# Expert tiles of a mixture-of-experts layer worked in pairs

**Profile.** The page is one execution under the profiler, slowest core; times in us unless marked ns, Lnnn a source line. Parts: engine busy times, 40 slices in busy tenths (PEclk is TensorE's granted clock), DMA queues, the critical chain, the costliest instruction groups (busy, mean ns, idle before and its releaser), DMA issues.

```text
span 3234.9 us, 93615 instructions
## 1 busy us (share of the span) xinstructions
PE 2929.8 (91%) x29668; PEld 1643.8 (51%) x29668; DVE 2637.9 (82%) x9722; ACT 2993.0 (93%) x8616; POOL 2051.3 (63%) x5434
## 2 busy tenths in 40 slices
PE   7899999999999989999999998999999999899875
PEld 3344444444555445555555544555555555455654
DVE  8677777777788788889889888889888988888765
ACT  3899999999999999999999999999999999999444
POOL 5577777776565476667656566667645755455367
PEclk9899999999999999999999999999999999999888
DMA  5433334333444444444453433354443443145565
GB/s 162 125 103 108 109 99 131 97 111 94 125 122 118 109 114 114 136 118 124 130 152 113 137 105 97 104 147 124 134 142 95 125 110 109 53 138 162 167 203 170
DMA packets 273807, 399.34 MB, mean 123 GB/s; under 512 B 57509, under 2 KB 173229, under 8 KB 273312
## 3 DMA queue, kind: packets, MB, share of 16 engines
q1 hardware_dynamic: 258064, 354.96, 37.8%
q0 software_dynamic: 14976, 37.34, 3.9%
q10 hardware_dynamic: 272, 1.05, 0.1%
HBM read 289.38 MB, written 104.40 MB: 122 GB/s over the span
## 4 chain that ended last, share of the span: by engine, by line
PE 22%; ACT 13%; DVE 8%; issue 7%; DMA 2%; POOL 2%; SPq 2%; DVEq 0%; POOLq 0%; ACTq 0%
ACT att_a L1436 6%; ACT att_t L1446 6%; PE scores L1254 5%; PE pv L1272 4%; DVE att_a L1555 4%; PE side L1241 2%; PE scores L1241 2%; PE scores L1406 1%; PE scores L1331 1%; PE scores L1256 1%; PE side L1406 1%; SPq L2067 1%; POOL out L2027 1%; DMA out<-runner_r,out_id 1%; DMA k_stack<-rowsT 1%
## 5 line engine op out<-in xcount | busy, mean ns | idle before, releaser
L1436 ACT ACTIVATE att_a<-att_a,neg_max 128x128 f32<-128x128 f32 (+7 forms) x2048 | 1802.9, 883 | 25.8 <-DVE neg_max L1555 25.0
L1446 ACT ACTIVATE att_t<-scores 128x1024 f32<-128x1024 f32 (+7 forms) x2048 | 1540.4, 753 | 34.7 <-PE scores L1256 32.7
L1254 PE MATMUL scores<-q_stack,k_stack 102*128 102x512 bf16 (+3 forms) x3072 | 841.9, 332 | 114.0 <-ACT att_t L1446 97.3
L1555 DVE CUSTOM_DVE_ANT_0 att_a<-scores,window 128x512 f32<-128x512 f32 (+3 forms) x1060 | 608.4, 585 | 167.9 <-ACT att_a L1436 69.1
L1272 PE MATMUL pv<-att_t,v_sb 128*32 128x256 f32 (+7 forms) x16384 | 722.7, 294 | 7.1 <-DVE o_sb L1593 4.7
L1555 DVE CUSTOM_DVE_ANT_0 att_a<-side,window 128x512 f32<-128x512 f32 (+3 forms) x988 | 569.9, 587 | 157.9 <-ACT att_a L1436 81.4
L1446 ACT ACTIVATION_READ_ACCUMULATOR att_t<-scores 128x1 f32 x2048 | 640.8, 313 | 0.0
L1436 ACT ACTIVATION_READ_ACCUMULATOR att_a<-att_a,neg_max 128x1 f32 x2048 | 631.1, 308 | 0.0
L1272 PEld LDWEIGHTS pv<-att_t,v_sb 128*32 128x32 f32 x16384 | 430.4, 110 | 352.8 <-issue 195.3
L1254 PEld LDWEIGHTS scores<-q_stack,k_stack 102*128 102x128 bf16 x3072 | 258.2, 98 | 506.9 <-ACT att_t L1446 328.9
L1241 PE MATMUL side<-k_stack,q_stack 99*128 99x512 bf16 (+3 forms) x1527 | 481.5, 334 | 31.7 <-DVE neg_max L1555 13.8
(11 more groups left out here) (342 smaller groups left out, 4754.3 us busy)
## 6 DMA issues: line engine op xcount, KB each, us to landing
runner_r<-in_experts SPq DMA_DIRECT2D x137, 384.0 KB, 3.9
of_proj<-in_xt SPq DMA_DIRECT2D x49, 1024.0 KB, 5.6
qk_parts<-of_proj SPq DMA_DIRECT2D x128, 384.0 KB, 2.8
q_stack<-qk_parts SPq DMA_DIRECT2D x256, 96.0 KB
k_stack<-qk_parts SPq DMA_DIRECT2D x256, 96.0 KB
q_stack<-qk_parts SPq DMA_DIRECT2D x256, 64.0 KB
k_stack<-qk_parts SPq DMA_DIRECT2D x256, 64.0 KB
head_out<-o_sb SPq DMA_DIRECT2D x252, 64.0 KB
```

The lines of the kernel that those rows point to most:

```text
L1254: engine.matmul(scores[:, c0:c1], ks[0:ROWS_B, j * P:(j + 1) * P], qs[0:ROWS_B, j * P + c0 - base:j * P + c1 - base], start=True, stop=True)
L1436: engine.activation(taken, taken, EXP, scale=-1.0, bias=neg_max[:, n, i:i + 1], accum_out=row_sum[:, n, i:i + 1]).then_inc(s_exp_a, 1)
L1446: engine.activation(att_t[:, ring:ring + end - base], scores[:, base:end], EXP, scale=SCALE, accum_out=col_sum[:, n, j:j + 1]).then_inc(s_ ...
L1555: engine.tensor_tensor_reduce(out=att_a[:, ring + low:ring + high], in0=piece_room(stage.bank, c), in1=window[:, T - A_LONG[p] + low:T - A ...
```

**Old kernel.**

| what | value |
|---|---|
| median of 3 executions | 3243.13 us (3237.18 to 3243.13) |
| the profiled execution's own time | 3236.69 us |
| its span | 3234.9 us |
| ScalarE (ACT) busy | 2993.0 us, 93% |
| TensorE (PE) busy | 2929.8 us, 91% |
| VectorE (DVE) busy | 2637.9 us, 82% |
| GpSimd (POOL) busy | 2051.3 us, 63% |
| mean granted TensorE clock | 0.975 of full speed |
| last attention exponential | starts at 3002.1 us |

**Task.**

```python
for i in range(H):
    att = jnp.einsum('btd,bsd->bts', q_rot, k_rot) * scale
    if cascade_bias is not None:
        att = att + cascade_w[i - 1] * cascade_bias
    att = jax.nn.softmax(jnp.where(causal, -jnp.inf, att), axis=-1)
    head_outputs.append(jnp.einsum('bts,bsd->btd', att, v[:, i]))
    cascade_bias = jnp.mean(att, axis=1, keepdims=True)
x = _layernorm(x + jnp.concatenate(head_outputs, axis=-1) @ Wproj)
# feed-forward, on x as rows of 256
logits = x @ gate_w.T
sel, rw = jnp.argmax(logits, axis=-1), jax.nn.sigmoid(jnp.max(logits, axis=-1))
for e in range(n_exp):
    xs = x * (rw * (sel == e))[:, None]
    g = xs @ w_gate[e].T
    u = xs @ w_up[e].T
    out = out + u * jax.nn.silu(g) @ w_down[e].T
x = _layernorm(x + out)
```

**Modification.** Two neighbouring tiles of a group form a pair and go through the stages together, on two runners whose buffers lie side by side. One PSUM bank holds a stage's result of both tiles, where it held that of one. The copy after the turn, the tanh, the gate, the up product and the add become one instruction over both tiles; the scaling and the statistics stay one instruction for each tile. TensorE does the same multiplications, two tiles in a stage; the gate and up products become two stages (t_gu, t_gu2), and the planner may put other work between them. Each of groups 0 to 2 has two chains of ten pairs instead of four chains of ten tiles (or nine); the last group has four chains of five pairs. A normalisation batch of groups 0 to 2 is a pair, where it was two successive tiles of one runner. Gathers, weight loads and stores stay one for each tile. The planner's durations are changed to match, and its orders are made anew. The routing of a group also waits for that of the group before.

```diff
--- before.py
+++ after.py
...
+    def pair(g, j):
+
+        return tuple(range(j, min(j + 2, TILES)))
+
+    def pairs_of(g, duo):
+
+        return list(range(2 * duo, TILES, RUN[g]))
...
-            job += [Stage("t_scale", n, after=(("t_gather", n),)), Stage("t_turn", n, hold=1.2), Stage("t_turned", n, frees=True),
-                    Stage("t_gu", n, hold=2.4, after=(("t_weights", n),)), Stage("t_tanh", n), Stage("t_gate", n),
+                out_before = tuple(("t_out", (g - 1, j)) for k in ahead[-BATCH:] for j in pair(g - 1, k))
+            gathered = tuple(("t_gather", (g, j)) for j in pair(g, first))
+            loaded = tuple(("t_weights", (g, j)) for j in pair(g, first))
+            job += [Stage("t_scale", n, after=gathered), Stage("t_turn", n, hold=1.6), Stage("t_turned", n, frees=True),
+                    Stage("t_gu", n, hold=4.0, after=loaded), Stage("t_gu2", n), Stage("t_tanh", n), Stage("t_gate", n),
                     Stage("t_up", n, frees=True),
-                    Stage("t_down", n, hold=1.2), Stage("t_add", n, frees=True, after=out_before), Stage("t_stat", n)]
+                    Stage("t_down", n, hold=1.6), Stage("t_add", n, frees=True, after=out_before), Stage("t_stat", n)]
         return job
...
+        return [pair(g, j) for duo in range(RUN[g] // 2) for j in pairs_of(g, duo)]
...
-        t_scale=("DVE", 0.34), t_turn=("PE", 0.3), t_turned=("DVE", 0.34), t_gu=("PE", 0.99), t_tanh=("ACT", 0.16),
-        t_gate=("DVE", 0.22), t_up=("DVE", 0.22), t_down=("PE", 0.52), t_add=("DVE", 0.34), t_stat=("DVE", 0.34),
+        t_scale=("DVE", 0.68), t_turn=("PE", 0.6), t_turned=("DVE", 0.6), t_gu=("PE", 0.99), t_gu2=("PE", 0.99), t_tanh=("ACT", 0.27),
+        t_gate=("DVE", 0.34), t_up=("DVE", 0.34), t_down=("PE", 0.95), t_add=("DVE", 0.6), t_stat=("DVE", 0.66),
...
+        duo_cols = [sb(f"runners_r{i}", [P, 2 * RUNNER_COLS])[:, :] for i in range(2)]
+        runner_cols = [duo_cols[i // 2][:, i % 2 * RUNNER_COLS:(i % 2 + 1) * RUNNER_COLS] for i in range(4)]
...
+        def views(n, what):
+
+            r, tiles = TILE_OF[n][0], pair(*n)
+            if len(tiles) == 2 and r in beside:
+                at, width = what(Offsets())
+                whole = beside[r].rearrange("p (a c) -> p a c", a=2)
+                return [(0, 2, whole[:, :, at:at + width])]
+            return [(k, 1, what(runners[r + k]).unsqueeze(1)) for k in range(len(tiles))]
...
+        def of_room(room, k, many):
+
+            return room[:, k * C:(k + many) * C].rearrange("p (a c) -> p a c", c=C)
...
                     elif kind == "t_turn":
-                        r = runner_of(n)
                         pe.wait_ge(s["t_scale"], nth["t_scale", n])
                         wait_bank(pe, stage.before)
-                        for k in range(KT):
-                            made = engine.transpose(room[:, k * P:(k + 1) * P], r.xw[:, k * P:(k + 1) * P], ident[:, :])
+                        for i, (g, j) in enumerate((n[0], j) for j in pair(*n)):
+                            for k in range(KT):
+                                made = engine.transpose(room[:, i * C + k * P:i * C + (k + 1) * P],
+                                                        runner_of((g, j)).xw[:, k * P:(k + 1) * P], ident[:, :])
                         made.then_inc(s["t_turn"], 1)
-                    elif kind == "t_gu":
-                        r = runner_of(n)
-                        pe.wait_ge(s["t_turned"], nth["t_turned", n])
-                        pe.wait_ge(r.w_sig, 16 * (RUN_NO[n] + 1))
-                        wait_bank(pe, stage.before)
-                        for two in range(2):
+                    elif kind in ("t_gu", "t_gu2"):
+                        two = 0 if kind == "t_gu" else 1
+                        if two == 0:
+                            pe.wait_ge(s["t_turned"], nth["t_turned", n])
+                            wait_bank(pe, stage.before)
+                        for i, (g, j) in enumerate((n[0], j) for j in pair(*n)):
+                            r = runner_of((g, j))
+                            pe.wait_ge(r.w_sig, 16 * (RUN_NO[g, j] + 1))
                             for k in range(KT):
-                                made = engine.matmul(room[:, two * P:(two + 1) * P], r.w_gu[:, k, two, :],
+                                made = engine.matmul(room[:, i * C + two * P:i * C + (two + 1) * P], r.w_gu[:, k, two, :],
                                                      r.xwT[:, k * P:(k + 1) * P], start=(k == 0), stop=(k == KT - 1))
-                        made.then_inc(s["t_gu"], 1)
+                        if two:
+                            made.then_inc(s["t_gu2"], 1)
                     elif kind == "t_down":
-                        r = runner_of(n)
                         pe.wait_ge(s["t_up"], nth["t_up", n])
                         wait_bank(pe, stage.before)
-                        engine.matmul(room[:, 0:C], r.hiddenT, r.w_down, start=True, stop=True).then_inc(s["t_down"], 1)
+                        for i, (g, j) in enumerate((n[0], j) for j in pair(*n)):
+                            r = runner_of((g, j))
+                            made = engine.matmul(room[:, i * C:(i + 1) * C], r.hiddenT, r.w_down, start=True, stop=True)
+                        made.then_inc(s["t_down"], 1)
...
                     elif kind == "t_tanh":
-                        r, was = runner_of(n), earlier(n)
-                        act.wait_ge(s["t_gu"], nth["t_gu", n])
+                        was = earlier(n)
+                        act.wait_ge(s["t_gu2"], nth["t_gu2", n])
                         if was:
                             act.wait_ge(s["t_up"], nth["t_up", was])
-                        engine.activation(r.half, room[:, 0:P], TANH, scale=0.5).then_inc(s["t_tanh"], 1)
+                        for k, many, half_ in views(n, lambda r: r.half):
+                            made = engine.activation(half_, of_room(room, k, many)[:, :, 0:P], TANH, scale=0.5)
+                        made.then_inc(s["t_tanh"], 1)
...
                         if was:
-                            dve.wait_ge(s["t_gu"], nth["t_gu", was])
-                        engine.tensor_copy(runner_of(n).xwT, room[:, 0:C]).then_inc(s["t_turned"], 1)
+                            dve.wait_ge(s["t_gu2"], nth["t_gu2", was])
+                        for k, many, xwT in views(n, lambda r: r.xwT):
+                            made = engine.tensor_copy(xwT, of_room(room, k, many)[:, :, 0:C])
+                        made.then_inc(s["t_turned"], 1)
                     elif kind == "t_scale":
-                        r, (b, _), was = runner_of(n), XS[n], earlier(n)
-                        dve.wait_ge(r.xs_sig[b], 16 * gathers[n])
+                        was = earlier(n)
                         if was:
                             dve.wait_ge(s["t_turn"], nth["t_turn", was])
-                        engine.tensor_scalar(r.xw, r.xs[b][:, 0:C], r.xs[b][:, C:ROW], None, ALU.mult).then_inc(s["t_scale"], 1)
+                        for g, j in ((n[0], j) for j in pair(*n)):
+                            r, b = runner_of((g, j)), XS[g, j][0]
+                            dve.wait_ge(r.xs_sig[b], 16 * gathers[g, j])
+                            made = engine.tensor_scalar(r.xw, r.xs[b][:, 0:C], r.xs[b][:, C:ROW], None, ALU.mult)
+                        made.then_inc(s["t_scale"], 1)
                     elif kind == "t_gate":
-                        r = runner_of(n)
                         dve.wait_ge(s["t_tanh"], nth["t_tanh", n])
-                        chained(engine.scalar_tensor_tensor(out=r.half, in0=r.half, scalar=1.0, in1=room[:, 0:P], op0=ALU.add,
-                                                            op1=ALU.mult))
+                        for k, many, half_ in views(n, lambda r: r.half):
+                            chained(engine.scalar_tensor_tensor(out=half_, in0=half_, scalar=1.0,
+                                                                in1=of_room(room, k, many)[:, :, 0:P], op0=ALU.add, op1=ALU.mult))
                     elif kind == "t_up":
-                        r, was = runner_of(n), earlier(n)
+                        was = earlier(n)
                         dve.wait_ge(s_dve, own[0])
                         if was:
                             dve.wait_ge(s["t_down"], nth["t_down", was])
-                        engine.scalar_tensor_tensor(out=r.hiddenT, in0=r.half, scalar=0.5, in1=room[:, P:2 * P], op0=ALU.mult,
-                                                    op1=ALU.mult).then_inc(s["t_up"], 1)
+                        for (k, many, half_), (_, _, hiddenT) in zip(views(n, lambda r: r.half), views(n, lambda r: r.hiddenT)):
+                            made = engine.scalar_tensor_tensor(out=hiddenT, in0=half_, scalar=0.5,
+                                                               in1=of_room(room, k, many)[:, :, P:2 * P], op0=ALU.mult, op1=ALU.mult)
```

(99 more changed lines are left out.)

16 lines of the change are left out of this document (10 added, 6 removed).

**Forecast.** It took ScalarE to set the pace up to 3003 us and GpSimd in the tail. Savings of 13 + 8 + 5 - 5 = 21 us from 3243 gave 3222 us, range 3196 to 3248.

**Effect.** The kernel now needs 0.55% more time.

The changed kernel takes 3256.86 us (median of 5, 3254.42 to 3265.02), against 3243.01 us for the kernel before beside it (3237.05 to 3243.13). The ratio is 1.0055, with a 95% interval of 1.0038 to 1.0072: slower by about 18 us at 3243 us. The two medians lie 14 us apart; the ratio is that of the two means (3258.5 and 3240.7 us). The profiled execution is the longest of the five (3265.02 us), so the traces lie further apart (28.3 us) than the medians; the traces are used for the mechanism, the ratios for its size.

What follows compares the result with a forecast made beforehand.

Steps and rivals of the forecast that it cites:

- The attention ends 13 us earlier: ScalarE up to 3003 us: a pair's tanh saves 0.26 us against two single ones, 13 us over 50 pairs.
- VectorE saves 0.58 us a pair: VectorE in the attention, off the path: four merged stages save 0.58 us a pair, 30 us in all.
- More of group 2's tiles are done before the attention ends: Attention: room on VectorE lets more group 2 tiles finish early; 5 us counted for the finishing of the last group.
- Fewer leftovers, 8 us off the tail: Tail, paced by GpSimd: 14 instructions beyond the last group's 88 cost up to 19 us; 8 us counted as saved.
- Longer pieces and fuller stages take back 5 us in the attention: Attention: longer VectorE and TensorE pieces and stages harder to place make ScalarE wait, costing 5 us.
- The change leaves the last group's 88 GpSimd instructions as they are: Tail, paced by GpSimd: 39 gathers, 39 stores and 10 for norms remain, 88 of 102 instructions in 137 us.
- The strongest other side: Attention and tail: doubled pieces fit gaps worse, group 2's chains lag, about 3260 us; slower by over 0.2% given 0.16.

**Why the prediction was wrong.**

The prediction was 3222 us, 21 us less than before, and the kernel became about 18 us slower (ratio 1.0055, interval 1.0038 to 1.0072).

The main cause: in the last group, pairs on the four runners (sets of tile buffers) that group 2's leftover tiles hold, those still to be worked when the last group is routed, form chains that start late and then take about 20 us a step; GpSimd, whose queue of gathers and stores sets the end, runs short of finished tiles. Undoing the pairs for just those runners in the last group brought the kernel back to 0.9996 (0.9987 to 1.0005) of the time before. Pairs in the last group alone, with the other groups single, cost 1.0039 (1.0025 to 1.0053). And with group 2's leftovers taken away (16 of its 39 tiles worked) the kernel took 3177.8 us in pairs and 3177.2 us single, equal within about 6 us. Pairs on these four runners with single tiles on the other four were not tried.

How it comes about, in the traces. Behind the last group's routing GpSimd issues the gathers and stores of all tiles, and before it did so almost without a break: 108 instructions in 144 us, 1.33 us each, with 13 us of waiting for other engines. To keep that pace it needs finished tiles. Group 2's leftovers occupy runners 0 to 3 until about 3140 us, some 65 us behind the routing in the changed kernel, and on each runner five tiles of the last group must follow one after another. On runner 3 the first of them has its statistics at 3168 us and the fifth at 3250 us with pairs, 20.5 us a step; with the last group single and everything else as changed, 3168 and 3223 us, 13.9 us a step. So the last tiles come 27 us later, and GpSimd waits 38 us for other engines instead of 13: 122 instructions took 188 us (1.54 us each) instead of 163. With the last group single it waits 14 us, and with just these four runners single 11 us.

In a pair's step every stage does both tiles before the next may start. This is the chain of waits of the changed kernel for its last pair, in order of time (start us, us, what; pieces under 0.05 us left out):

```profile
3238.79 0.81 ACT runners_r L1549 x2
3239.65 1.13 PE side L1439 x4
3240.80 0.60 ACT runners_r L1539
3241.44 3.80 PE scores L1451 x16
3245.26 0.39 ACT runners_r L1557
3245.67 0.43 DVE runners_r L1915
3246.13 0.43 DVE runners_r L1923
3246.61 2.09 PE scores L1460 x4
3248.72 0.70 DVE runners_r L1936
3249.44 0.77 DVE of_proj L1942 x2
```

Scaling, turn, copy, gate and up, tanh, gate, up, down, add and statistics take 11.4 us without a pause between them, and beside them only GpSimd's stores run; merging saved about 0.15 us in each VectorE stage that it touched. This last step took 16.6 us from statistics to statistics. The other 5 us lie before the scaling, which stands on ScalarE behind the normalisation of four earlier tiles, and that waited for VectorE and GpSimd until 3236.7 us.

TensorE's part of the 11.4 us is drawn out by its clock. The granted clock was 0.50 of full speed then, the lower of its two levels, and TensorE took 7.0 us; a pair's gate and up products (16 matmuls) took 3.80 us, where the same 16 took 1.95 us in a stretch of the same trace at the full clock. The last pair's stretch, and then that one:

```profile
3238.80:3250.20 11.40, 6.98 (x24) 5.38 (x24) 2.29 (x5) 1.76 (x4) 3.98 (x4) 0.50 0.11 37
3081.35:3083.30 1.95, 1.94 (x17) 1.75 (x15) 1.69 (x5) 0.00 (x0) 1.35 (x2) 1.00 0.24 77
```

Turn and down took 1.13 and 2.09 us here, and 0.66 and 1.13 us at the full clock (from 3087.4 and 3203.5 us). By these rows I estimate that the lower clock cost this step 3.3 us. Over the whole stretch behind the routing the granted clock was 0.75, against 0.87 before and 0.83 with the last group single. That two single tiles overlap on the engines, where a pair's stages follow one another, is argued and not shown. How much of the 6.6 us a step is that, how much the clock, and how much the order on ScalarE was not separated.

Step by step:

- *The attention ends 13 us earlier, as 50 tanh of 475 ns replace 100 of 367 ns.* This step failed. It took the length of an instruction's record in the profile as what ScalarE gives up, but neighbouring records overlap. From the start of a tanh to the next start, less the idle time between them, it was 0.164 us for a tile (98 of them, 16.1 us in all, between 1200 us and the last exponential) and 0.259 us for a pair (49, 12.7 us): 3.4 us saved. ScalarE's idle time in the same stretch grew by 3.8 us (39.5 to 43.3), and the last exponential came 1.4 us earlier. With groups 0 and 1 alone in pairs the ratio was 0.9993 (0.9982 to 1.0004), which excludes the 9 us that this step gives for two groups. The Trainium skill, page "ScalarE: Activation LUTs", section "What ACT_TABLE_LOAD costs", says that back-to-back ACTIVATEs overlap by about 93 ns. The trace here shows more for the tanh between exponentials: on average 0.37 us of record against 0.164 us to the next start.
- *VectorE saves 0.58 us a pair.* Right: 686 ns for 512 columns and 416 ns for 256. VectorE fell from 2637.9 to 2607.3 us busy. But VectorE did not set the end in the attention. The Trainium skill, page "Perfetto Trace Analysis", section "Optimizing Scalar/DVE Operations", says that grouping into larger operations can improve throughput if the engine is saturated. In line with that, grouping gained no time here on an engine that was 82% busy.
- *More of group 2's tiles are done before the attention ends, so the finishing of the last group gets 5 us shorter.* The sign was right by luck, as the reason was false: 16 of group 2's tiles in place of 19 were done before the last exponential. The finishing and routing took 14.5 us less, as 8 tiles in place of 12 had their statistics during it and 15 in place of 8 came behind it. The other traces fit: with 12 tiles it took 88 to 92 us, with 8 it took 74, with none 59 to 63.
- *Fewer leftovers, 8 us off the tail.* Wrong in sign. Group 2's work left behind the routing grew: stores and gathers there rose from 92 to 104, of which 78 are the last group's. Alone this cost nothing, as the routing ended 15 us sooner: with the last group single, and as many leftovers, the ratio was 1.0002 (0.9991 to 1.0013).
- *Longer pieces and fuller stages take back 5 us in the attention.* About right: ScalarE's idle time grew by those 3.8 us, and that before the widest exponentials from 13.5 to 18.3 us. Three traces with groups 0 to 2 in pairs have 42.5 to 43.3 us of idle time, two with these groups single 39.5 and 40.2.
- *The change leaves the last group's 88 GpSimd instructions as they are, so their time stays.* This is the step that decided. The count stayed, but the prediction took it for granted that the queue would stay full, and GpSimd waited 25 us more for other engines. It counted what each engine has to do, and not how long a chain of dependent stages takes.
- *The strongest other side: chains of group 2 lag and more is left to the tail, about 3260 us.* Near in time, and right that more was left to the tail, but more leftovers alone cost nothing, and exponentials that wait more came to those few us only.

**What to carry to other kernels.**

Merging the same stage of two tiles halves the number of independent chains and lengthens each step; where chains start late and must be walked one tile after another to the end, look at first start plus steps times step time before counting the instructions saved. A full queue is full only as long as its suppliers keep up: check whether each late chain can still deliver in the time that the queue gives it. Read what an instruction costs an in-order engine from start to next start, not from the length of its record.

**What the runs showed of the hardware.**

Two things were unexpected. A tanh of 128 columns between exponentials held ScalarE for 0.164 us on average though its record averaged 0.37 us, and one of 256 columns for 0.259 us though its record averaged 0.46 us. And the same work on TensorE (644 and 645 matmuls) was busy for 118.12 us in a stretch with a granted clock of 0.75 and for 109.54 us in one of 0.83; 16 equal matmuls took 3.80 us at 0.50 and 1.95 us at the full clock.
